# Two graph layers over a 4096 x 4096 matrix: another order of units, a split last unit and GpSimd scales at the end of the third product

### Which function is being tuned?

```python
def _layernorm(x, eps=1e-05):
    m = jnp.mean(x, axis=-1, keepdims=True)
    v = jnp.var(x, axis=-1, keepdims=True)
    return (x - m) / jnp.sqrt(v + eps)

coefs = jnp.exp(-evals * t_eff)[:, None]
spec = adj.T @ x                                   # first product
x = _layernorm(x + adj @ (coefs * spec))           # second product
rowsum = adj.sum(axis=1)
d = where(isinf(rowsum ** -0.5), 0.0, rowsum ** -0.5)
h = (d[:, None] * adj * d[None, :]) @ x            # third product
out = _layernorm(x + h @ W.T + b)
```

### What was edited?

Units of the third product. The first six groups keep their order. Of groups 6 and 7 banks 0 to 4 are done group by group, and then banks 5, 6 and 7 take group 6 and group 7 one after the other. In the 64 places of the product, counted from 0, bank 0 to 4 end at 53 to 57, bank 5 at 59, bank 6 at 61, bank 7 at 63.

ScalarE copies a bank out where its last unit is over, rounds the unit six ahead, and runs `finish` of a bank two units after the bank's end. VectorE alternates its last five `split_low` with `layer(0)` to `layer(4)`. The last unit is done in two halves of 256 columns; the second goes to bank 1, and VectorE adds it to the first. Its weights products write banks 0, 0, 2 and 3, its norm is taken in two halves of two tiles, the last tile is normalised on VectorE, and the last store is done in two. In every norm the sum with epsilon, the negated mean, the shift and the products with `d_inv` are done on GpSimd beside the power.

```diff
--- before.py
+++ after.py
...
@@ -46,6 +48,17 @@
     EVACS = 3
     NORMS = 2 * GROUPS
     EPS = 1e-5
+    PAIRED = 3
+    HALF = GROUP // 2
+    HALF_BANK = BANK // 2
+    LAST_TILE = TILES - GROUP
+    LAST_BANKS = [0, 0, 2, 3]
+
+    order = [(g, k) for g in range(GROUPS - 2) for k in range(BANKS)]
+    order += [(g, k) for g in (GROUPS - 2, GROUPS - 1) for k in range(BANKS - PAIRED)]
+    order += [(g, k) for k in range(BANKS - PAIRED, BANKS) for g in (GROUPS - 2, GROUPS - 1)]
+    ends = [2 * PASS + order.index((GROUPS - 1, k)) for k in range(BANKS)]
+    ended_by = {u: k for k, u in enumerate(ends)}
 
     ctx = ExitStack()
     with ctx:
@@ -83,6 +96,7 @@
         moments = sb("moments", [P, NORMS, GROUP, 2])
         var_eps = sb("var_eps", [P, NORMS, GROUP])
         rstd = sb("rstd", [P, NORMS, GROUP])
+        minus_mean = sb("minus_mean", [P, NORMS, GROUP])
         shift = sb("shift", [P, NORMS, GROUP])
         d_rstd = sb("d_rstd", [P, GROUPS, GROUP])
         d_shift = sb("d_shift", [P, GROUPS, GROUP])
@@ -110,8 +124,15 @@
...
@@ -144,7 +165,8 @@
                     tile, h = divmod(s, HALVES)
                     source = adj[tile * P:(tile + 1) * P, h * UNIT:(h + 1) * UNIT]
                 else:
-                    source = adj_t[s * P:(s + 1) * P, :]
+                    row = s if pas == 1 else order[s][0] * BANKS + order[s][1]
+                    source = adj_t[row * P:(row + 1) * P, :]
                 sp.dma_start(raw[u % RAWS][:, :], source).then_inc(raw_loaded[u % RAWS], 16)
 
             def reload_x(h):
@@ -162,11 +184,20 @@
                 if u == PASS + LAST + RAWS:
                     reload_x(1)
                 load(u)
-            for k in range(BANKS):
+            for k in range(BANKS - 1):
                 sp.wait_ge(result_ready, k + 1)
                 cols = slice(k * GROUP * C, (k + 1) * GROUP * C)
                 sp.dma_start(group_tiles(out[:, cols]), nodes[:, tiles_of(k), :]).then_inc(stored, 16)
-            sp.wait_ge(stored, 16 * BANKS)
+            for h in range(2):
+                if h == 0:
+                    sp.wait_ge(result_ready, BANKS)
+                else:
+                    sp.wait_ge(result_ready, BANKS + 1)
+                    sp.wait_ge(last_normed, 1)
+                first = LAST_TILE + h * HALF
+                sp.dma_start(out[:, first * C:(first + HALF) * C].rearrange("p (m c) -> p m c", m=HALF),
+                             nodes[:, first:first + HALF, :]).then_inc(stored, 16)
+            sp.wait_ge(stored, 16 * (BANKS + 1))
 
         @block.scalar
         def _(act):
@@ -199,8 +230,10 @@
 
             def evacuate(c):
                 pas, k = divmod(c, BANKS)
-                if pas > 0:
-                    act.wait_ge(products_done, pas * PASS + LAST + k + 1)
+                if pas == 2:
+                    act.wait_ge(products_done, ends[k] + 1)
+                elif pas == 1:
+                    act.wait_ge(products_done, PASS + LAST + k + 1)
                 elif k % HALF_BANKS == HALF_BANKS - 1:
                     act.wait_ge(products_done, PASS - HALVES + k // HALF_BANKS + 1)
                 else:
@@ -209,6 +242,12 @@
                     act.wait_ge(turned, c - EVACS + 1)
                 act.activation(evac[c % EVACS][:, :], psum[k][:, :], ACT.Copy).then_inc(evacuated, 1)
 
+            def evacuate_first_half():
+                act.wait_ge(half_done, 1)
+                act.wait_ge(turned, 3 * BANKS - EVACS)
+                act.activation(evac[(3 * BANKS - 1) % EVACS][:, :], psum[BANKS - 1][:, :], ACT.Copy)\
+                    .then_inc(half_evacuated, 1)
+
             def scale(g):
                 act.wait_ge(scales_ready, g + 1)
                 if g:
@@ -220,9 +259,9 @@
                 act.wait_ge(scaled_ready, g + 1)
                 stat_high_part(2 * GROUPS + g)
 
-            def normalise(c):
+            def normalise(c, members=range(GROUP)):
                 g = c % GROUPS
-                for m in range(GROUP):
+                for m in members:
                     rows = nodes[:, g * GROUP + m, :]
                     last = act.activation(rows, rows, ACT.Identity, bias=shift[:, c, m:m + 1],
                                           scale=rstd[:, c, m:m + 1])
@@ -266,22 +305,31 @@
                 if k == 5:
                     normalise(0).then_inc(normed, 1)
                 split_high(PASS + LAST + HIGHS + k)
-            for u in range(2 * PASS + HIGHS, 2 * PASS + LAST + HIGHS):
+            for u in range(2 * PASS + HIGHS, ends[0] + HIGHS):
                 split_high(u)
                 g = (u - 2 * PASS) // BANKS + 1
-                if g < GROUPS and u % BANKS == 6:
+                if g < GROUPS - 1 and u % BANKS == 6:
                     scale(g)
-                if g < GROUPS and u % BANKS == 7:
+                if g < GROUPS - 1 and u % BANKS == 7:
                     normalise(g).then_inc(normed, 1)
-
-            for k in range(BANKS):
-                evacuate(2 * BANKS + k)
-                if 2 * PASS + LAST + HIGHS + k < UNITS:
-                    split_high(2 * PASS + LAST + HIGHS + k)
-                if k >= 4:
-                    finish(k - 4)
-            for k in range(4, BANKS):
-                finish(k)
+                if u == 2 * PASS + LAST - 3:
+                    scale(GROUPS - 1)
+                if u == 2 * PASS + LAST - 2:
+                    normalise(GROUPS - 1).then_inc(normed, 1)
+
+            for u in range(ends[0], UNITS - 1):
+                if u in ended_by:
+                    evacuate(2 * BANKS + ended_by[u])
+                if u + HIGHS < UNITS:
+                    split_high(u + HIGHS)
+                if u - 2 in ended_by:
+                    finish(ended_by[u - 2])
+            evacuate_first_half()
+            finish(BANKS - 2)
+            act.wait_ge(half_scales, 1)
+            normalise(NORMS - 1, range(HALF)).then_inc(result_ready, 1)
+            act.wait_ge(half_scales, 2)
+            normalise(NORMS - 1, range(HALF, HALF + 1)).then_inc(result_ready, 1)
 
         @block.tensor
         def _(pe):
@@ -321,8 +369,9 @@
                 mm.then_inc(products_done if q == HALF_BANKS - 1 else bank_done, 1)
 
             def bank_products(u, between=None):
-                G, k = divmod(u, BANKS)
-                pas, g = divmod(G, GROUPS)
+                pas, s = divmod(u, PASS)
+                g, k = order[s] if pas == 2 else divmod(s, BANKS)
+                G = pas * GROUPS + g
                 if k == 0:
                     pe.wait_ge(stat_ready, G + 1)
                 if g == 0:
@@ -344,6 +393,39 @@
                     mm = pe.matmul(psum[k][:, :], s_high[:, m, :], a_low[:, cols], start=False,
                                    stop=(g == GROUPS - 1 and m == GROUP - 1))
                 mm.then_inc(products_done, 1)
+
+            def half_products(h, between=None):
+                u, k, G = UNITS - 1, BANKS - 1, 3 * GROUPS - 1
+                s_high, s_low = stat_high[G % STATS], stat_low[G % STATS]
+                a_high, a_low = high[u % HIGHS], low[u % LOWS]
+                to = psum[1 if h else k][:, h * HALF_BANK:(h + 1) * HALF_BANK]
+                if h:
+                    pe.wait_ge(layer_added, 4)
+                pe.wait_ge(high_ready, u + 1)
+                for m in range(GROUP):
+                    cols = slice(m * BANK + h * HALF_BANK, m * BANK + (h + 1) * HALF_BANK)
+                    pe.matmul(to, s_low[:, m, :], a_high[:, cols], start=(h == 1 and m == 0), stop=False)
+                for m in range(GROUP):
+                    cols = slice(m * BANK + h * HALF_BANK, m * BANK + (h + 1) * HALF_BANK)
+                    pe.matmul(to, s_high[:, m, :], a_high[:, cols], start=False, stop=False)
+                if between:
+                    between()
+                pe.wait_ge(low_ready, u + 1)
+                for m in range(GROUP):
+                    cols = slice(m * BANK + h * HALF_BANK, m * BANK + (h + 1) * HALF_BANK)
+                    mm = pe.matmul(to, s_high[:, m, :], a_low[:, cols], start=False, stop=(m == GROUP - 1))
+                mm.then_inc(half_done, 1)
+
+            def weigh_tile(m):
+                cols = slice(m * P, (m + 1) * P)
+                return pe.matmul(psum[LAST_BANKS[m]][:, cols],
+                                 evac[(3 * BANKS - 1) % EVACS][:, cols], w_t_sb[:, :], start=True, stop=True)
+
+            def weigh_first_half():
+                pe.wait_ge(half_evacuated, 1)
+                for m in range(HALF):
+                    mm = weigh_tile(m)
+                mm.then_inc(tile_turned, 1)
 
             def turn(c):
                 k = c % BANKS
@@ -380,14 +462,20 @@
             for k in range(1, BANKS):
                 bank_products(PASS + LAST + k, between=lambda: turn(BANKS + k - 1))
             bank_products(2 * PASS, between=lambda: turn(2 * BANKS - 1))
-            for u in range(2 * PASS + 1, 2 * PASS + LAST):
```

(145 more changed lines are left out.)

### What does the profiler show before the change?

How to read it: one execution, slowest core, us unless ns; L and a number is a source line. 1 busy time by engine, 2 the same in 40 slices (tenths; PEclk the granted TensorE clock), 3 DMA queues, 4 the chain that set the end, 5 groups by cost and what they waited for, 6 DMA issues and landing times.

```text
span 561.2 us, 6481 instructions
## 1 busy us (share of the span) xinstructions
PE 540.6 (96%) x2432; PEld 447.8 (80%) x2432; DVE 496.2 (88%) x455; ACT 434.7 (77%) x402; POOL 40.2 (7%) x24
## 2 busy tenths in 40 slices
PE   2999999999999999999999999999999999999992
PEld 2888888888888888888888888888888888888881
DVE  3889899899898899888888888998999999998795
ACT  4878777878887967777777777879888978878646
POOL 0000000000000000500000000222022021020022
PEclk9999999999999999999999999999999999999997
DMA  8999999999999999999999999989999999994013
GB/s 284 424 419 420 422 420 417 423 419 420 420 420 421 422 420 422 422 420 420 422 419 417 420 419 421 361 322 337 374 394 415 402 370 378 399 364 196 0 39 113
DMA packets 30847, 208.19 MB, mean 371 GB/s; under 512 B 3680, under 2 KB 3936, under 8 KB 5984
## 3 DMA queue, kind: packets, MB, share of 16 engines
q1 hardware_dynamic: 30240, 207.63, 91.3%
q10 hardware_dynamic: 576, 0.15, 0.1%
HBM read 205.67 MB, written 2.10 MB: 370 GB/s over the span
## 4 chain that ended last, share of the span: by engine, by line
PE 92%; DVE 2%; issue 1%; POOL 1%; DMA 1%; ACT 1%; POOLq 0%; ACTq 0%; SPq 0%; DVEq 0%
PE bank L344 20%; PE bank L338 20%; PE bank L335 20%; PE bank L298 10%; PE bank L301 10%; PE bank L305 10%; PE bank L353 1%; POOL rstd L405 1%; DMA raw<-in_adj_dram 1%; DVE stats L446 1%; DVE moments L449 0%; ACT high L184 0%; PE bank L316 0%; PE bank L317 0%; PE bank L320 0%
## 5 line engine op out<-in xcount | busy, mean ns | idle before, releaser
L421 DVE TENSOR_TENSOR low<-raw,high 128x2048 fp32r<-128x2048 f32 x192 | 436.6, 2289 | 48.4 <-PE bank L344 20.0
L187 ACT ACTIVATE high<-raw 128x2048 fp32r<-128x2048 f32 x128 | 243.2, 1915 | 61.3 <-PE bank L344 59.6
L184 ACT ACTIVATE high<-raw 128x2048 fp32r<-128x2048 f32 x64 | 122.9, 1921 | 36.4 <-DMA raw<-in_adj_dram 36.4
L344 PE MATMUL bank<-low,stat_high 128*128 128x512 f32 x512 | 138.4, 392 | 0.0
L335 PE MATMUL bank<-high,stat_low 128*128 128x512 f32 x512 | 137.2, 390 | 0.0
L338 PE MATMUL bank<-high,stat_high 128*128 128x512 f32 x512 | 136.9, 389 | 0.0
L338 PEld LDWEIGHTS bank<-high,stat_high 128*128 128x128 f32 x512 | 96.1, 188 | 20.1
L335 PEld LDWEIGHTS bank<-high,stat_low 128*128 128x128 f32 x512 | 95.9, 188 | 20.0
L344 PEld LDWEIGHTS bank<-low,stat_high 128*128 128x128 f32 x512 | 95.0, 188 | 18.9
L298 PE MATMUL bank<-high,stat_low 128*128 128x512 f32 x248 | 67.6, 395 | 10.1 <-ACT high L184 10.1
L301 PE MATMUL bank<-high,stat_high 128*128 128x512 f32 x248 | 67.1, 393 | 0.0
(11 more groups left out here) (39 smaller groups left out, 123.9 us busy)
## 6 DMA issues: line engine op xcount, KB each, us to landing
raw<-in_adj_t_dram SPq DMA_DIRECT2D x128, 1024.0 KB, 8.4
raw<-in_adj_dram SPq DMA_DIRECT2D x64, 1024.0 KB, 21.2
nodes<-in_x_dram SPq DMA_DIRECT2D x8, 256.0 KB, 21.1
nodes<-in_x_dram SPq DMA_DIRECT2D x2, 1024.0 KB, 9.5
out_dram<-nodes SPq DMA_DIRECT2D x8, 256.0 KB, 2.1
w_t_sb<-in_w_t_dram ACTq DMA_DIRECT2D x1, 64.0 KB, 9.2
bias_row<-in_b_dram ACTq DMA_DIRECT2D x1, 64.0 KB, 10.3
evals_sb<-in_evals_dram ACTq DMA_DIRECT2D x1, 16.0 KB, 3.7
```

Of the source, the lines that this page charges most:

```text
L184: act.activation(high[u % HIGHS][:, :], raw[u % RAWS][:, :], ACT.Copy, accum_out=row_parts[:, tile:tile + 1, h]).then_inc(high_ready, 1)
L187: act.activation(high[u % HIGHS][:, :], raw[u % RAWS][:, :], ACT.Copy).then_inc(high_ready, 1)
L344: mm = pe.matmul(psum[k][:, :], s_high[:, m, :], a_low[:, cols], start=False, stop=(g == GROUPS - 1 and m == GROUP - 1))
L421: dve.tensor_tensor(low[u % LOWS][:, :], raw[u % RAWS][:, :], high[u % HIGHS][:, :].bitcast(fp32), ALU.subtract).then_inc(low_ready, 1)
```

### How long did it take before?

| what | value |
|---|---|
| time, median of 3 (lowest to highest) | 562.15 us (562.08 to 563.08) |
| profiled execution, its time and its span | 563.05 us, span 561.2 us |
| busy share of the span | PE 96%, PE weight loads 80%, DVE 88%, ACT 77%, POOL 7% |
| chain that ended last | PE 92%, DVE 2%, POOL 1%, DMA 1% |
| one pass of four 512-column matmuls in the chain | 0.91 us (three in a unit) |
| `evac<-bank`, mean of one | 596 ns |
| last unit's products end, last weights product ends | 549.67 us, 551.52 us |
| last normalisation ends | 558.79 us |
| store of 256 KB, median from issue to landing | 2.1 us |

### What did the forecast say?

The prediction took TensorE to bound the kernel up to its last unit, with an 11.5 us chain through other engines behind it. Sum: 562.15 - 3.5 (shorter chain) + 5.8 (stalls) = 564.5 us, range 561.0 to 567.5.

### What happened to the run time?

The kernel now needs 5.2% more time.

The changed kernel takes 591.99 us, median of 4 runs (591.31 to 592.69), beside 562.49 us of the kernel before. The ratio is 1.0523 (95% interval 1.051 to 1.0535): 29.5 us slower. The profiled execution has a span of 589.5 us.

What follows compares the result with a forecast made beforehand.

Steps and rivals of the forecast that it cites:

- The shorter end: Behind the third product's last unit: a chain of 6.5 us in place of 11.5, gaining about 3.5 us net.
- The term for narrow matmuls: In the split last unit: 256-column matmuls may wait for weight loads, making it perhaps 1 us longer.
- Copies behind finishes: At banks 3 to 5: ScalarE copies late behind finishes, so TensorE stalls 4 to 6.5 us, likeliest 5.8.
- About 2 us on top: At the end, GpSimd's steps behind a layer meet a split, adding about 2 us to a stall of some 3.8.
- The way out that the forecast named: At the end: GpSimd steps slip between splits, half-width matmuls take half, stall under 3, chain gives 4.5: 560.6 us; faster 0.17.

### Why was the prediction wrong?

The forecast was 564.5 us, within 561.0 to 567.5, slower being likeliest; the kernel took 592.0. The direction was right, but by luck in the main: the reason given for it, TensorE waiting for late copies at the end, accounts for a small part, and the main cause was not in the sum. Without that main cause the kernel took 567.3 us, which the forecast's range would have held.

**The main cause: the small norm steps on GpSimd in the middle of the third product, 24 of the 29.5 us.** With the small steps of all norms moved to GpSimd, and everything else as before, the kernel took 586.5 us (562.8 before). With the first eight norms put back on VectorE and the whole new end kept, it took 567.3 us. Between the moments (mean and variance of a group) and `d_shift`, which ScalarE needs to scale the next stationary operand `scaled`, stand six steps on GpSimd that depend on each other for the most part, each on 128x4 numbers. While VectorE runs its splits (`low = raw - high`) back to back, a step takes up to 2.36 us, and the power 2.93; where VectorE does layers instead, the same steps take 0.20 to 0.24 and the power 1.04. Together they take 11.6 us, where the way to `d_shift` was 7.1 us before. ScalarE, which executes in order, stands in front of `scaled`, its roundings come late, so do the splits, and so do the next statistics: a ring of 24.86 us a group, where TensorE needs 21.76. The lateness also reaches the end of the product: with the small steps moved alone, TensorE waited 4.15 us for the copy of the first bank.

**How the ring was told from mere contention.** With the statistics taken three units earlier in the changed kernel and the work the same, the kernel took 570.6 us. Two groups still had 11.6 us of small steps, and the next statistics followed after 20.0 and 20.95 us in place of 24.86; the later groups had 7.6 to 9.7 us of them and came every 21.76 us. A split took 2287 ns after the change and 2289 before: VectorE lost nothing while it ran. So the delay costs only as far as somebody waits for it.

On what makes the steps slow, the traces of the changed kernel show that an add or a product that starts beside a split ends within about 0.1 us of that split's end, and a power 0.9 us behind it (426.55 and 427.43, for one). Beside the bias addition, which takes 0.68 us and has two inputs in SBUF, a step took 0.65 us and ended with it too. Beside the addition of a bank to the nodes, which is as long but has one input in PSUM, a step took 0.23 us (352.70, in a bank addition that ends at 353.15). With the statistics three units earlier one group met no instruction of VectorE at all, and its six steps took 2.3 us (382.95 to 385.18). The step beside a bank addition, in the changed kernel's timeline:

```profile
352.46 0.69 DVE L551 TENSOR_TENSOR nodes<-bank,nodes 128x512 f32<-128x512 f32 x1
...
352.70 0.23 POOL L500 TENSOR_SCALAR var_eps<-moments 128x4 f32<-128x4 f32 x1
```

The Trainium skill, "SBUF — State Buffer", section "Who interferes with whom", says that a VectorE instruction with two SBUF inputs contends with a GpSimd instruction that reads SBUF, that the port pair they share is an exclusive lock, and that the order of issue decides who blocks. The traces agree for GpSimd: `low` has `raw` and `high` as inputs in SBUF, and a step that takes 0.23 us alone took 2.18 beside it. In the other direction they show no wait: a split took 2.26 to 2.30 us in each of these kernels. No run here changed the form of the split itself, so this mechanism rests on the traces.

**The step of the prediction that failed** is that the change was costed only at the end of the product; the small steps of the first eight norms, in and ahead of the middle of the third product, were put at nothing without a reason. The title of this document names only the end too, but the diff had `for c in range(NORMS - 1)` on GpSimd, with `d_rstd` and `d_shift` for the first eight. The warning stood in the page before: the power took 1999 ns in the mean over sixteen, but 1.01 us in each of the eight at the end, so nearly 3 us in the eight others. The prediction drew that very number and used it for the end alone. What was missing was the slack of the ring before: by estimate about 7.1 and 13.2 us, 20.3 in all, against 21.76, so some 1.4 us to spare, and the change added 4.5.

**The shorter end: the total right, two terms off against each other.** The forecast gave it 3.5 us net, with a chain of 6.5 us behind the last unit in place of 11.5. With the first eight norms back and the copies of the banks put ahead of the finishes, the kernel took 558.75 us, 4.06 less than before (ratio 0.9929, 0.9914 to 0.9944). The chain of the changed kernel took 7.2 us (582.26 to 589.5), 0.7 more than forecast. The term for narrow matmuls was too big: a pass of four 256-column matmuls takes 0.48 us against 0.91 for 512 columns, so six of them cost 0.16 us more than three, where 1 us was set down.

**Copies behind finishes: the mechanism right, the size too small.** The forecast had TensorE wait 5.8 us for copies that ScalarE makes behind a finish (the normalisation of an earlier bank) whose scales are not there. With the first eight norms back, moving those copies ahead gave 8.6 us. The waits themselves were 4.6 us, less than forecast; the rest is mostly TensorE at a lower clock behind them, which the sum did not have. "About 2 us on top" for GpSimd beside a split was right: in the changed kernel, with a split alongside, the way from moments to shift took 4.0 us (550.72 to 554.68), without one 2.0 (574.14 to 576.15). The way out that the forecast named, steps that slip between splits, did not come: in the middle of the changed kernel no step that met a split ended before it.

**Added up:** about 24.6 us for the small steps of the first eight norms, about 8.6 for late copies with the slower clock behind them, less about 4 for the shorter end. These are the differences between kernels that were changed one part after the other, so they add to the whole (29.2) by construction; taken out in another order, the parts could differ, as those steps moved alone cost 23.7 us with the last eight norms' steps among them.

### What carries over to other kernels?

Work off the critical path still has a time by which it must be done. Before moving a step to another engine, follow the ring from it to whoever waits for it in order and back to its own inputs, add it up, and set it against the period of the engine that bounds; here 4.5 us more in a ring with 1.4 to spare cost 3.1 us in every group. Where it can't be faster, start it earlier: three units earlier gave back 21.4 us with the same instructions. And on an engine that executes in order, put what the bounding engine needs (a copy of 0.6 us) ahead of whatever may wait.

### What did the runs show of the hardware?

- GpSimd on 128x4 fp32: 0.20 to 0.24 us for an add or a product and 1.04 for a power, 0.71 for a power on 128x2; with VectorE's two-input splits back to back, up to 2.36 us and 2.93 (3.22 for one power that started just ahead of a split). Steps of 0.53 to 1.29 us either started when part of a split was over, or stood beside a two-input instruction of 0.68 us; they too ended within about 0.1 us of it.
- TensorE's granted clock fell to its lower level (1.2 GHz) behind waits of 1.91 and 2.67 us in the kernel with the first eight norms back: a weights product took 1.88 and 2.08 us in place of 1.05. In the changed kernel it fell behind a wait of 3.18 us (0.65 of full speed from 530 to 535 us) and did not fall behind one of 3.31 (1.00 from 555 to 560 us):

```profile
532.14 2.08 PE L384 MATMUL bank<-high,stat_low 128*128 128x512 f32 x4 [3.18 <-DVE stat_low L538]
...
556.89 1.16 PE L443 MATMUL bank<-w_t_sb,evac 128*128 128x128 f32 x8 [3.31 <-ACT evac L243]
```

So here the length of a single wait does not tell whether the clock falls. Behind the one of 2.67 us a weights product and three passes took 6.65 us (545.19 to 551.84) in place of 3.62, so the slower clock cost 3.0 us on top of the wait.

The Trainium skill, "TensorE: Matmul & The Clock Gate", section "Part 1: The HAM clock gate", has two levels, 1.2 and 2.4 GHz, the lower one being the default that activity releases; that agrees with the pass of four 512-column matmuls taking 2.05 us at 0.50 of the clock and 1.07 at 1.00.
